# Moving the prologue's small products of a fused attention and feed-forward kernel

## The chip, the cores and the metric

The kernel runs on one core of a Trainium2 chip. The metric is the device time of one execution in microseconds (us), as the median of several runs. TensorE (PE in the rows) multiplies, VectorE (DVE), ScalarE (ACT) and GpSimd (POOL) do the elementwise work, and SyncE (SP) issues most of the transfers.

## The reference

Eight sequences of 1024 tokens with 256 features go through linear attention with 16 heads, a layer norm, a feed-forward net with ternary weights, and another layer norm. Cut to what matters:

```
q = elu(x @ Wq.T + bq) + 1;  k = elu(x @ Wk.T + bk) + 1;  v = x @ Wv.T + bv
KV = einsum('bhsd,bhsm->bhmd', k, v)                  # the state, one per sequence
Z  = 1 / (einsum('bhsd,bhd->bhs', q, k.sum(axis=2)) + 1e-6)
x  = layernorm(x + einsum('bhsd,bhmd,bhs->bshm', q, KV, Z).reshape(...) @ Wo.T + bo)
# ternary(w): s = 1 / mean(|w|);  clip(round(w * s), -1, 1) / s
h  = layer_norm(x) * ln1_g + ln1_b
h  = gelu(h @ ternary(w1).T + b1)
h  = layer_norm(h) * ln2_g + ln2_b
x  = layernorm(x + h @ ternary(w2).T + b2)
```

## The kernel before

**Tiling.** The 8192 tokens are 16 halves of 512 tokens, two to a sequence; a half is four tiles of 128. Every engine has its own program, and semaphores tie the programs together. Each engine works strictly in the order that is written. Halves 0 and 1 are written out, halves 2 to 11 are a loop of five laps, 12 and 13 are written out again, and 14 and 15 are an interleaved tail.

**Precision.** A product with fp32 accuracy is made from two parts (`hi`, rounded to fp32r, and `lo`, the rest). ScalarE makes `hi` (`x_hi`, `hi_parts`), and VectorE makes `lo` (`x_lo`, `lo_parts`).

**A half.** `half(h)` computes the attention and the first feed-forward product of half h, the second product of the half before, and also the queries, keys, values and state of half h + 2. In TensorE's program it goes: `project_q` (column 0) and `project_kv(0)` for half h + 2; four `attend`; `project_kv(1)`; eight turns (transposes) of the attention; `project_q` (column 1); `project_o`; `project_kv(2)` and `(3)`; the state products of tiles 0 and 1; eight turns of z (`turn_z`); the state products of tiles 2 and 3; then `feed_1`.

**The prologue.** Ahead of half 0 stand the queries, keys and values of halves 0 and 1, and their state sum. A key tile goes from TensorE through ScalarE (`keys_values`: copy of v, Relu, Exp) to VectorE (`make_k`), which frees the bank of M. A query column goes likewise through `exps_q` and `make_q`. `make_kv` turns the finished state sum into `kv`, which `attend` needs. Among this stands the preparation of the feed-forward weights:

- `sum_abs`: four reductions of |w1| and |w2| on VectorE, then one 128x2 product with ones on TensorE that sums them over the partitions, and two reciprocals.
- `round_w`, `clip_w`, `floor_w`: three passes of VectorE over each weight, w1 and w2.
- the c1 products: 16 products of w1 with two columns, whose sum with b1 is the bias `b1_all` of the Gelu.
- the w2 row products: 16 products of w2 with the rows `gc2_hi` and `gc2_lo`, in half 0 (`w2_times_rows`), copied by `make_ce_rows` and spread by `spread_rows`.

**Banks.** PSUM has three banks T, two M, two F and one for the state. A use of T may start once the use three earlier has been drained: `pe.wait_ge(t_drained, u - 2)`. Each engine's program counts the same sequence of uses, so a product that moves needs its `tu.take()` moved on all three engines. `sum_state(h, kv_drained, tiles)` waits until that many M tiles have been drained; before, both calls of the prologue wait for all four tiles of their half:

```
            sum_state(Half(1), 2 * NT)
            pe.wait_ge(prep, PREP_TERN1)
```

`prep` is a semaphore that counts VectorE's preparing steps; `PREP_ABS`, `PREP_TERN1`, `PREP_END` and `PREP_TERN2` are its values at |w| summed, w1 and the c1 parts ready, b1 ready and w2 ready.

Of the kernel before, what the change touches and what calls it, by code (L numbers as in the profile page):

```python
# [28 lines left out]
ALU = mybir.AluOpType  # L29
# [19 lines left out]


# [14 lines left out]
def block_kernel(nc, x, x_turned, wq, wkv, wo, w1, w2, vectors, bk, bv, bo, b2, out):  # L65
# [16 lines left out]
    T_PRO, M_PRO, F_PRO = 2, 2 * NT, 2 * EC  # L82
    T_AT, M_AT, F_AT = [T_PRO], [M_PRO], [F_PRO]
    for n in range(NH + 1):
        near, late = n < NH - 2, n >= 1
        T_AT.append(T_AT[n] + NT + EC + OT + NT * late + EC + 2 * (n == 0) + NT)
        M_AT.append(M_AT[n] + (n >= 2) + NT * near + (NT - 1) * late)
        F_AT.append(F_AT[n] + EC * near + HC)
# [12 lines left out]
    def rows_used(h):  # L101

        return T_AT[h.n] + 2 * T_PER * h.lap + NT + EC + (h.n >= 1) + OT
# [15 lines left out]
    with ExitStack() as ctx:  # L119
# [393 lines left out]
        def _(pe):  # L513
# [64 lines left out]
            def attend(h, t, tu):  # L578
# [5 lines left out]
                pe.wait_ge(t_drained, u - 2)  # L584
# [110 lines left out]
            for j in range(HC):  # L695
                for ec in range(EC):
                    mm = pe.matmul(T[bank][:, 2 * j:2 * j + 2], w1_t[:, ec, j * P:j * P + P], c1_parts[:, ec],  # L697
                                   start=(ec == 0), stop=(ec == EC - 1))
            mm.then_inc(t_filled, 1)
            assert tu.k == T_PRO and mu.k == M_PRO and fu.k == F_PRO  # L700

            def w2_times_rows(tu):
# [3 lines left out]
                pe.wait_ge(prep, PREP_TERN2)  # L706
                for j in range(HC):
                    for part in (gc2_hi, gc2_lo):
                        mm = pe.matmul(T[bank][0:2, 0:E], part[:, j], w2_t[:, j],
                                       start=(j == 0 and part is gc2_hi), stop=(j == HC - 1 and part is gc2_lo))  # L710
                mm.then_inc(t_filled, 1)
# [10 lines left out]
            def half(h):  # L722
# [7 lines left out]
                attend(h, 1, tu)  # L730
                if h.n >= 2:
# [3 lines left out]
                attn_drained = tu.first + tu.k  # L735
                if near:
                    project_kv(1, mu)
                    first_keys_drained = mu.first + mu.k
                pe.wait_ge(t_drained, attn_drained)
# [18 lines left out]
                if h.n == 0:  # L758
                    w2_times_rows(tu)
# [3 lines left out]
                if late:  # L763
                    feed_2(h.ahead(-1), 0, mu)
                if near:
# [82 lines left out]
        def _(act):  # L848
# [64 lines left out]
            for c in range(EC):  # L913
                exps_q(Half(0), c, fu)
            for t in range(NT):
                keys_values(Half(0), t, mu)
            tu.take()
            for c in range(EC):
                exps_q(Half(1), c, fu)
            for t in range(2):  # L920
                keys_values(Half(1), t, mu)
            x_hi(Half(2), xt_hi)
            for t in range(2, NT):
                keys_values(Half(1), t, mu)
            weight_hi(2, wo_hi[:], wo_raw)
            tu.take()

            def half(h):
                tu, mu, fu = t_uses(h), m_uses(h), f_uses(h)
                near, late = h.n < NH - 2, h.n >= 1  # L930
                for t in range(NT):
# [7 lines left out]
                for t in range(OT + NT * late + (h.n == 0)):  # L939
# [6 lines left out]
                hi_parts(h_hi_made, ht_hi, tu, scale="g1")  # L946
                if h.n < NH - 3:
# [65 lines left out]
        def _(dve):  # L1013
# [221 lines left out]
            for c in range(EC):  # L1235
                make_q(Half(0), c, fu)
            make_k(Half(0), 0, mu)
            sum_abs(0, w1_raw, 0, HC // 2)
            make_k(Half(0), 1, mu)
            sum_abs(0, w1_raw, HC // 2, HC)  # L1240
            make_k(Half(0), 2, mu)
            sum_abs(1, w2_raw, 0, HC // 2)
            make_k(Half(0), 3, mu)
# [4 lines left out]
            make_q(Half(1), 0, fu)  # L1248
# [15 lines left out]
            make_k(Half(1), 2, mu)  # L1264
            floor_w(w1_raw, w1_t[:].rearrange("p c h -> p (c h)"))
            done(dve.tensor_copy(c1_parts[:, :, 0], vec[:, VEC["c1"][0]:VEC["c1"][0] + EC]))
            make_k(Half(1), 3, mu)
# [3 lines left out]
            assert steps[0] == PREP_TERN1  # L1271
            dve.wait_ge(w_loaded[2], 16)
            weight_lo(2, wo_raw, wo_hi[:], wo_lo[:])
            dve.wait_ge(rows_loaded, 48)
            make_kv(Half(1))
            u, bank = tu.take()
            dve.wait_ge(t_filled, u + 1)
            products = T[bank][:, 0:2 * HC].rearrange("p (j i) -> p j i", i=2)
            done(dve.scalar_tensor_tensor(b1_lo[:], products[:, :, 1], step[:, 0:1],
                                          vec[:, VEC["b1"][0]:VEC["b1"][0] + HC], ALU.mult, ALU.add))  # L1280
            settled()
            dve.scalar_tensor_tensor(b1_all[:], products[:, :, 0], step[:, 0:1], b1_lo[:], ALU.mult,
                                     ALU.add).then_inc(t_drained, 1)
            dve.wait_ge(t_drained, u + 1)
            done(dve.memset(unused[:, 2:3], 0.0))
            assert steps[0] == PREP_END and tu.k == T_PRO
            round_w(1, w2_raw)
            done(dve.tensor_copy(gc2_hi[:], gc2[:]))
            clip_w(w2_raw)
# [27 lines left out]
            def half(h):  # L1317
                tu, mu, fu = t_uses(h), m_uses(h), f_uses(h)
                near, late = h.n < NH - 2, h.n >= 1
                make_attn(h, tu, 0)  # L1320
                if near:
# [4 lines left out]
                if near:  # L1326
                    make_q(h.ahead(2), 0, fu)
                lo_parts(a_hi_made, h.at(EC), at_hi, at_lo, tu)
# [17 lines left out]
                stats_drained = tu.first + tu.k  # L1346
                if h.n == 0:
                    make_ce_rows(tu)
                lo_parts(h_hi_made, h.at(EC), ht_hi, ht_lo, tu, scale="g1")
# [139 lines left out]
PREP_END = 23  # L1489
# [54 lines left out]
```

## Time and profile before

| | us |
|---|---|
| median of 3 runs | 612.71 |
| the three runs | 611.90, 612.71, 616.58 |
| the profiled execution | 616.27 |
| its span (first to last instruction) | 614.6 |
| around the span | 1.67 |
| TensorE busy | 595.6 (97%) |
| VectorE busy | 523.9 (85%) |
| ScalarE and GpSimd busy | 385.5 and 385.4 (63%) |
| mean granted clock of TensorE, share of full | 0.989 |

The span is the time on which the rows stand, and the profiled execution is its span and 1.67 us around it. The profiled execution is 3.56 us above the median and near the slowest of the three runs.

### The profile page before, as it was taken

How to read it: one execution, taken by the hardware profiler on the slowest of the kernel's cores; microseconds unless marked ns; L12 is line 12 of the kernel's file. 1: busy time of each engine (PE TensorE's matmuls, PEld its weight loads, DVE VectorE, ACT ScalarE, POOL GpSimd, SP SyncE). 2: the span in 40 equal slices, each digit the busy share in tenths (PEclk: the TensorE clock that was granted, in tenths of full speed). 3: DMA queues.
4: the chain of work that ended last, by engine and by line, in shares of the span. 5: the costliest groups of instructions: out<-in, count | busy, mean ns of one | idle time of the engine just before them, and what ended most of it. 6: DMA issues, size and time to landing. Idle time of an engine off the chain costs nothing.

```text
span 614.6 us, 12199 instructions
## 1 busy us (share of the span) xinstructions
PE 595.6 (97%) x3898; PEld 530.6 (86%) x3898; DVE 523.9 (85%) x1342; ACT 385.5 (63%) x660; POOL 385.4 (63%) x553
## 2 busy tenths in 40 slices
PE   8899999999999999999999999999999999999995
PEld 6687688998989899898989989898998989997785
DVE  6857787879998789988898799987899978888997
ACT  6616947577684757768475776847667684724661
POOL 1404318369394866939486693957669295798483
PEclk9969999999999999999999999999999999999999
DMA  8401111010302010030201102020110101000002
GB/s 313 151 9 36 35 34 36 1 36 2 103 1 102 0 68 34 0 102 0 102 0 68 34 0 102 0 102 0 68 34 1 70 2 69 1 35 2 34 2 104
DMA packets 8673, 29.09 MB, mean 47 GB/s; under 512 B 1090, under 2 KB 1732, under 8 KB 8388
## 3 DMA queue, kind: packets, MB, share of 16 engines
q1 hardware_dynamic: 8352, 28.45, 13.1%
q10 hardware_dynamic: 292, 0.28, 0.2%
q8 instruction: 16, 0.26, 0.2%
q14 instruction: 13, 0.11, 0.1%
HBM read 20.33 MB, written 8.39 MB: 47 GB/s over the span
## 4 chain that ended last, share of the span: by engine, by line
PE 85%; DVE 8%; ACT 2%; issue 1%; POOL 1%; DMA 1%; SPq 0%; POOLq 0%; DVEq 0%
PE F L622 17%; PE M L643 17%; PE M L557 14%; PE T L519 11%; PE T L598 7%; PE F L543 6%; PE state L572 5%; PE T L586 4%; PE T L530 2%; DVE g_lo L1164 2%; PE M L561 1%; DVE st L1083 1%; DMA xt_raw<-in_x_turned 1%; DVE y L1141 1%; PE T L697 1%
## 5 line engine op out<-in xcount | busy, mean ns | idle before, releaser
L1164 DVE SCALAR_TENSOR_TENSOR g_lo<-g,vec,g_hi 128x512 fp32r<-128x512 f32 x128 | 113.8, 892 | 21.2 <-ACT g_hi L887 20.4
L882 ACT ACTIVATE g<-F,b_all,step 128x512 f32<-128x512 f32 x128 | 99.6, 778 | 51.4 <-PE F L622 51.0
L643 PE MATMUL M<-w_t,g_hi 128*128 128x256 f32 x496 | 124.8, 289 | 1.1 <-DVE g_lo L1164 0.6
L643 PE MATMUL M<-w_t,g_lo 128*128 128x256 f32 x496 | 121.5, 281 | 0.0
L622 PE MATMUL F<-at_hi,w_t 128*128 128x512 f32 x240 | 100.2, 418 | 1.4 <-DVE at_lo L1022 0.9
L643 PEld LDWEIGHTS M<-w_t,g_hi 128*128 128x128 f32 x496 | 93.3, 188 | 3.4 <-DVE g_lo L1164 1.0
L440 POOL TENSOR_TENSOR r<-var,minus_half 128x4 f32<-128x4 f32 x16 | 16.8, 1047 | 126.5 <-DVE var L1117 126.5
L622 PE MATMUL F<-at_lo,w_t 128*128 128x512 f32 x240 | 95.0, 396 | 0.0
L643 PEld LDWEIGHTS M<-w_t,g_lo 128*128 128x128 f32 x496 | 93.6, 189 | 1.2
L887 ACT ACTIVATE g_hi<-g,vec 128x512 fp32r<-128x512 f32 x128 | 89.8, 714 | 0.0
L1083 DVE BATCH_NORM_STATS2 st<-T 128x6 f32<-128x512 f32 x128 | 86.9, 685 | 1.1 <-PE T L519 1.1
L384 POOL TENSOR_TENSOR x_bo<-x_bo,bo_all 128x256 f32<-128x256 f32 x64 | 70.7, 1136 | 15.5 <-DMA x_bo<-in_x 15.4
L519 PE MATMUL T<-ident,g 128*128 128x128 f32 x512 | 74.0, 274 | 2.1 <-DVE st L1083 1.9
L519 PEld LDWEIGHTS T<-ident,g 128*128 128x128 f32 x512 | 60.4, 141 | 16.8 <-ACT g L882 2.7
L869 ACT ACTIVATE v_sb<-M 128x256 f32<-128x256 f32 x64 | 24.4, 382 | 75.9 <-PE M L561 75.8
L415 POOL TENSOR_TENSOR x_e<-x_e,mean_rows 128x256 f32<-128x256 f32 x60 | 56.7, 957 | 0.0
L460 POOL TENSOR_TENSOR x_e<-x_e,e_all 128x256 f32<-128x256 f32 x64 | 47.7, 778 | 11.6 <-DVE e_all L1312 5.8
L622 PEld LDWEIGHTS F<-at_hi,w_t 128*128 128x128 f32 x240 | 45.2, 189 | 9.3 <-ACT g L882 1.6
L622 PEld LDWEIGHTS F<-at_lo,w_t 128*128 128x128 f32 x240 | 45.4, 189 | 6.9
L398 POOL TENSOR_TENSOR r<-var,minus_half 128x4 f32<-128x4 f32 x16 | 16.6, 1036 | 52.8 <-DVE minus_mean L1093 52.8
L853 ACT ACTIVATE at_hi<-T 128x512 fp32r<-128x512 f32 x30 | 16.3, 596 | 53.2 <-PE T L519 53.2
L450 POOL TENSOR_SCALAR x_e<-y,r,shift 128x256 f32<-128x256 f32 x60 | 43.9, 747 | 0.1
(190 smaller groups left out, 1469.9 us busy)
## 6 DMA issues: line engine op xcount, KB each, us to landing
x_bo<-in_x SPq DMA_DIRECT2D x16, 512.0 KB, 3.3
xt_raw<-in_x_turned SPq DMA_DIRECT2D x15, 512.0 KB, 3.7
out<-y SPq DMA_DIRECT2D x15, 512.0 KB, 2.9
g<-in_w SPq DMA_DIRECT2D x2, 1024.0 KB, 8.9
xt_raw<-in_x_turned SPq DMA_DIRECT2D x2, 256.0 KB, 3.7
attn<-in_wkv SPq DMA_DIRECT2D x1, 512.0 KB, 5.1
y<-in_wq ACTq DMA_DIRECT2D x1, 256.0 KB, 3.7
y<-in_wo SPq DMA_DIRECT2D x1, 256.0 KB, 9.2
```

The source lines that it names most:

```text
L384: rows = pool.tensor_tensor(x_bo[:, h.par, t], x_bo[:, h.par, t], bo_all[:], ALU.add)
L415: pool.tensor_tensor(x1_e[:, h.par, t - 1], x1_e[:, h.par, t - 1], mean_rows[:, (t - 1) % 2], ALU.add).then_inc(x1_c_made, 1)
L450: pool.tensor_scalar(x1_e[:, h.par, t], y1[:, t], r1[:, 0, t:t + 1], shift1[:, t:t + 1], ALU.mult, ALU.add).then_inc(x1_made, 1)
L460: pool.tensor_tensor(x1_e[:, h.par, t], x1_e[:, h.par, t], e_all[:], ALU.add).then_inc(x1_e_made, 1)
L519: mm = pe.transpose(T[bank][:, at * P:at * P + P], src, ident[:])
L557: pe.matmul(M[bank][:], xt[:, ec, t * P:t * P + P], w[:, ec], start=(k == 0), stop=False)
L622: mm = pe.matmul(F[bank][:], w1_t[:, ec, j * P:j * P + P], part[:, ec], start=(k == 0), stop=(k == 2 * EC - 1))
L643: mm = pe.matmul(rows[:, 0:E], part[:, h.par, j, t * P:t * P + P], w2_t[:, j], start=(j == 0 and part is g_hi), stop=(j == HC - 1 and part ...
L882: act.activation(g[:, j], F[bank][:], ACT.Gelu, scale=step[:, 0:1], bias=b1_all[:, j:j + 1]).then_inc(gelu_made, 1)
L887: act.activation(g_hi[:, h.par, j], g[:, j], ACT.Identity, scale=vcol("g2", j)).then_inc(g_hi_made, 1)
L1083: dve.bn_stats(st2[:, t, part], T[bank][:]).then_inc(t_drained, 1)
L1164: dve.scalar_tensor_tensor(g_lo[:, h.par, j], g[:, j], vcol("g2", j), f32(g_hi[:, h.par, j]), ALU.mult, ALU.subtract).then_inc(g_lo_made, 1)
```

## The change

Four things move, and no arithmetic is added or left out.

1. **State sums.** TensorE sums the state tile by tile, each tile's products behind a wait for that tile alone. For half 0 this stands ahead of the product that sums |w|. On VectorE `make_k(Half(1), 3)` goes ahead of `floor_w` of w1, and `make_kv` follows `floor_w` directly.
2. **Order at the start.** ScalarE and VectorE take key tiles 0 and 1 of half 0 between its query columns 0 and 1, and the |w| reductions come later. ScalarE makes `x_hi(Half(2))` ahead of the key tiles of half 1.
3. **The c1 products** go from the end of the prologue into half 0, behind its four `attend` and `project_kv(1)`; `project_kv(1)` itself goes between `attend` 1 and 2. The making of b1 (`make_b1`) goes behind `make_q` in half 0, and `clip_w` of w2 goes from ahead of half 0 to behind its first two attention tiles.
4. **The w2 row products** are split: eight stay ahead of `turn_z`, eight go behind it, and `make_ce_rows` goes behind `lo_parts` of h.

```diff
-            sum_state(Half(0), NT)
+            for t in range(NT):
+                sum_state(Half(0), t + 1, (t,))
             pe.wait_ge(prep, PREP_ABS)
...
-            sum_state(Half(1), 2 * NT)
-            pe.wait_ge(prep, PREP_TERN1)
-            u, bank = tu.take()
...
+            for t in range(NT):
+                sum_state(Half(1), NT + t + 1, (t,))
...
                 attend(h, 1, tu)
+                if h.n == 0:
+                    project_kv(1, mu)
...
                 attn_drained = tu.first + tu.k
...
+                if h.n == 0:
+                    w1_times_c1(tu)
                 pe.wait_ge(t_drained, attn_drained)
...
                 if h.n == 0:
-                    w2_times_rows(tu)
+                    rows_u, rows_bank = tu.ahead(EC)
+                    pe.wait_ge(t_drained, rows_u - 2)
+                    pe.wait_ge(prep, PREP_TERN2)
+                    w2_times_rows(rows_bank, range(0, HC // 2))
...
                 h_turned = turn_z(h, tu)
...
+                if h.n == 0:
+                    tu.take()
+                    w2_times_rows(rows_bank, range(HC // 2, HC)).then_inc(t_filled, 1)
```

`w1_times_c1` is the old code behind a wait for its bank:

```
            def w1_times_c1(tu):

                u, bank = tu.take()
                pe.wait_ge(t_drained, u - 2)
                pe.wait_ge(prep, PREP_TERN1)
```

TensorE, from the last key/value tile of half 1 to the first query product of half 2. L572 (now L576) is the state sum, L697 the c1 products. Before:

```order
L561 MATMUL M<-bk_parts,ones_r 128x256
L572 MATMUL state<-v_sb,k_sb 128x129 [waits m_drained]
L572 MATMUL state<-v_sb,k_sb 128x129 x7
L697 MATMUL T<-c_parts,w_t 128x2 [waits prep]
L697 MATMUL T<-c_parts,w_t 128x2 x15
L543 MATMUL F<-xt_hi,wq_hi 128x512 [waits q_made,xt_made]
```

The same place now:

```order
L565 MATMUL M<-bk_parts,ones_r 128x256
L576 MATMUL state<-v_sb,k_sb 128x129 [waits m_drained]
L576 MATMUL state<-v_sb,k_sb 128x129
L576 MATMUL state<-v_sb,k_sb 128x129 [waits m_drained]
L576 MATMUL state<-v_sb,k_sb 128x129
L576 MATMUL state<-v_sb,k_sb 128x129 [waits m_drained]
L576 MATMUL state<-v_sb,k_sb 128x129
L576 MATMUL state<-v_sb,k_sb 128x129 [waits m_drained]
L576 MATMUL state<-v_sb,k_sb 128x129
L547 MATMUL F<-xt_hi,wq_hi 128x512 [waits q_made,xt_made]
```

One wait has become four, and the c1 products are gone from here.

VectorE at the start, from the first query column of half 0 to the sum of |w| (L1217, now L1236, is a reduction of |w|; L1246, now L1266, their sum). Before:

```order
L1030 SCALAR_TENSOR_TENSOR q_t<-F,bq_plus,z 128x512 [waits exp_q_made] x2
L1037 TENSOR_TENSOR k_sb<-exp_k,M 128x256 [waits exp_k_made]
L1217 TENSOR_REDUCE abs_part<-g 128x4 [waits w1_loaded]
L1037 TENSOR_TENSOR k_sb<-exp_k,M 128x256 [waits exp_k_made]
L1217 TENSOR_REDUCE abs_part<-g 128x4 [waits w1_loaded]
L1037 TENSOR_TENSOR k_sb<-exp_k,M 128x256 [waits exp_k_made]
L1217 TENSOR_REDUCE abs_part<-g 128x4 [waits w2_loaded]
L1037 TENSOR_TENSOR k_sb<-exp_k,M 128x256 [waits exp_k_made]
L1217 TENSOR_REDUCE abs_part<-g 128x4 [waits w2_loaded]
L1246 TENSOR_REDUCE abs_sum<-abs_part 128x2 [waits prep]
```

The same place now:

```order
L1049 SCALAR_TENSOR_TENSOR q_t<-F,bq_plus,z 128x512 [waits exp_q_made]
L1056 TENSOR_TENSOR k_sb<-exp_k,M 128x256 [waits exp_k_made] x2
L1049 SCALAR_TENSOR_TENSOR q_t<-F,bq_plus,z 128x512 [waits exp_q_made]
L1236 TENSOR_REDUCE abs_part<-g 128x4 [waits w1_loaded]
L1056 TENSOR_TENSOR k_sb<-exp_k,M 128x256 [waits exp_k_made]
L1236 TENSOR_REDUCE abs_part<-g 128x4 [waits w1_loaded]
L1056 TENSOR_TENSOR k_sb<-exp_k,M 128x256 [waits exp_k_made]
L1236 TENSOR_REDUCE abs_part<-g 128x4 [waits w2_loaded]
L1049 SCALAR_TENSOR_TENSOR q_t<-F,bq_plus,z 128x512 [waits exp_q_made]
L1236 TENSOR_REDUCE abs_part<-g 128x4 [waits w2_loaded]
L1266 TENSOR_REDUCE abs_sum<-abs_part 128x2 [waits prep]
```

The first reduction now stands behind both query columns and two key tiles, and a query column of half 1 stands inside the series.

VectorE around the first attention tiles of half 0 (L1225/L1244 is `round_w`, L1229/L1248 is `clip_w`). Before:

```order
L1279 SCALAR_TENSOR_TENSOR b_lo<-T,step,vec 128x8 [waits t_filled]
L1282 SCALAR_TENSOR_TENSOR b_all<-T,step,b_lo 128x8 [waits prep]
L1285 MEMSET unused 128x1 [waits t_drained]
L1225 TENSOR_SCALAR g<-g,quant 128x2048 [waits prep]
L1288 CAST gc_hi<-gc 128x16
L1229 TENSOR_SCALAR g<-g 128x2048 [waits prep]
L1068 TENSOR_SCALAR den<-T 128x16 [waits t_filled] x2
L1072 RECIPROCAL inv_den<-den 128x16 [waits attn_step] x2
L1075 TENSOR_TENSOR attn<-T,inv_den 128x256 [waits attn_step] x2
L1037 TENSOR_TENSOR k_sb<-exp_k,M 128x256 [waits exp_k_made]
```

The same place now:

```order
L1201 TENSOR_TENSOR wo_lo<-y,wo_hi 128x512 [waits w_hi_made,w_loaded_2]
L1244 TENSOR_SCALAR g<-g,quant 128x2048 [waits prep]
L1087 TENSOR_SCALAR den<-T 128x16 [waits t_filled] x2
L1091 RECIPROCAL inv_den<-den 128x16 [waits attn_step] x2
L1094 TENSOR_TENSOR attn<-T,inv_den 128x256 [waits attn_step] x2
L1248 TENSOR_SCALAR g<-g 128x2048 [waits prep]
L1056 TENSOR_TENSOR k_sb<-exp_k,M 128x256 [waits exp_k_made]
L1087 TENSOR_SCALAR den<-T 128x16 [waits t_filled] x2
```

The wait for the c1 products is gone from here, and the clip stands between the two pairs of attention tiles.

## Rows read from the trace of the kernel before

**Rows 1.** The page: TensorE's granted clock in 40 slices, in tenths of full speed.

```profile
PEclk9969999999999999999999999999999999999999
```

**Rows 2.** Timeline of TensorE: start, duration (us), engine, line, what.

```profile
30.40 2.71 PE L572 MATMUL state<-v_sb,k_sb 128*128 128x129 f32 x16 [1.90 <-DVE k_sb L1037]
32.76 3.55 PE L697 MATMUL T<-c_parts,w_t 128*128 128x2 f32 x16
36.18 0.77 PE L543 MATMUL F<-xt_hi,wq_hi 128*128 128x512 f32 x1
...
45.80 1.04 PE L519 MATMUL T<-ident,attn 128*128 128x128 f32 x8
```

**Rows 3.** Windows of one microsecond; the third number from the end is the granted clock.

```profile
31.00:32.00 1.00, 1.00 (x9) 1.00 (x9) 0.04 (x1) 0.00 (x0) 0.00 (x0) 0.81 0.06 21
32.00:33.00 1.00, 1.00 (x8) 1.00 (x6) 0.00 (x0) 0.00 (x0) 0.00 (x0) 0.50 0.00 0
...
41.00:42.00 1.00, 1.00 (x6) 0.89 (x5) 0.00 (x0) 0.11 (x1) 0.00 (x0) 0.57 0.00 0
```

**Rows 4.** Timeline of TensorE in half 1, where the granted clock is full.

```profile
72.55 0.48 PE L543 MATMUL F<-xt_hi,wq_hi 128*128 128x512 f32 x1
...
75.54 1.55 PE L586 MATMUL T<-kv,q_t 128*128 128x136 f32 x12
```

**Rows 5.** Timeline of the prologue: TensorE, ScalarE and VectorE.

```profile
11.90 0.28 PE L561 MATMUL M<-bk_parts,ones_r 128*128 128x256 f32 x1
...
18.01 0.69 ACT L861 ACTIVATE z<-F,minus_bq 128x512 f32<-128x512 f32 x1 [0.20 <-PE F L543]
...
18.18 1.21 DVE L1217 TENSOR_REDUCE abs_part<-g 128x4 f32<-128x1024 f32 x1
...
19.43 0.17 DVE L1246 TENSOR_REDUCE abs_sum<-abs_part 128x2 f32<-128x16 f32 x1
...
19.65 0.38 PE L687 MATMUL T<-abs_sum,ones 128*128 128x2 f32 x2 [0.27 <-DVE abs_sum L1246]
...
19.90 2.03 PE L572 MATMUL state<-v_sb,k_sb 128*128 128x129 f32 x16
...
21.68 0.72 PE L557 MATMUL M<-wkv_hi,at_hi 128*128 128x512 f32 x2
...
23.49 0.39 ACT L869 ACTIVATE v_sb<-M 128x256 f32<-128x256 f32 x1 [2.72 <-PE M L561]
...
24.73 0.42 DVE L1037 TENSOR_TENSOR k_sb<-exp_k,M 128x256 f32<-128x256 f32 x1 [0.82 <-ACT exp_k L875]
```

**Rows 6.** Timeline of VectorE, from the last key tile to the turned attention.

```profile
29.93 0.41 DVE L1037 TENSOR_TENSOR k_sb<-exp_k,M 128x256 f32<-128x256 f32 x1
...
33.22 0.16 DVE L1048 COPY k_sum<-state 128x2 f32<-128x2 f32 x1 [2.17 <-PE state L572]
...
36.35 0.23 DVE L1279 SCALAR_TENSOR_TENSOR b_lo<-T,step,vec 128x8 f32<-128x8 f32 x1 [1.53 <-PE T L697]
...
37.00 1.29 DVE L1225 TENSOR_SCALAR g<-g,quant 128x2048 f32<-128x2048 f32 x1
...
38.40 1.23 DVE L1229 TENSOR_SCALAR g<-g 128x2048 f32<-128x2048 f32 x1
...
47.06 1.29 DVE L1020 TENSOR_TENSOR at_lo<-T,at_hi 128x512 fp32r<-128x512 f32 x2 [0.79 <-ACT at_hi L853]
```

**Rows 7.** Timeline of VectorE in half 1: a pair of attention tiles, then the query column.

```profile
78.04 0.42 DVE L1068 TENSOR_SCALAR den<-T 128x16 f32<-128x16 f32 x2
...
79.33 0.74 DVE L1030 SCALAR_TENSOR_TENSOR q_t<-F,bq_plus,z 128x512 f32<-128x512 f32 x1
```

**Rows 8.** Timeline of TensorE: z's turning and the first feed-forward product of half 0.

```profile
57.13 1.04 PE L530 MATMUL T<-ident,z 128*128 128x128 f32 x8
...
59.96 0.50 PE L622 MATMUL F<-at_hi,w_t 128*128 128x512 f32 x1 [0.89 <-DVE at_lo L1022]
```

**Rows 9.** The chain of waits: the w2 row products of half 0.

```profile
54.58 1.83 PE T L709 x16
```

More of the change, by code:

```diff
@@ L47, in take, with ahead @@
         self.k += 1
+        return self.first + k, (self.bank + k) % self.banks
+    def ahead(self, n):
+        k = self.k + n
         return self.first + k, (self.bank + k) % self.banks
@@ L930, in half @@
                 near, late = h.n < NH - 2, h.n >= 1
-                for t in range(NT):
+                for t in range(NT + (h.n == 0)):
                     tu.take()
@@ L938, in half @@
                 hi_parts(a_hi_made, at_hi, tu)
-                for t in range(OT + NT * late + (h.n == 0)):
+                for t in range(OT + NT * late):
                     tu.take()
@@ L946, in half @@
                 hi_parts(h_hi_made, ht_hi, tu, scale="g1")
+                if h.n == 0:
+                    tu.take()
                 if h.n < NH - 3:
@@ L1233, in floor_w @@
                 done(dve.tensor_scalar(dst, w, -1.0, None, ALU.max))
-            for c in range(EC):
-                make_q(Half(0), c, fu)
+            make_q(Half(0), 0, fu)
             make_k(Half(0), 0, mu)
+            make_k(Half(0), 1, mu)
+            make_q(Half(0), 1, fu)
             sum_abs(0, w1_raw, 0, HC // 2)
-            make_k(Half(0), 1, mu)
+            make_k(Half(0), 2, mu)
             sum_abs(0, w1_raw, HC // 2, HC)
-            make_k(Half(0), 2, mu)
+            make_k(Half(0), 3, mu)
             sum_abs(1, w2_raw, 0, HC // 2)
-            make_k(Half(0), 3, mu)
+            make_q(Half(1), 0, fu)
             sum_abs(1, w2_raw, HC // 2, HC)
@@ L1264, in _ @@
             make_k(Half(1), 2, mu)
+            make_k(Half(1), 3, mu)
             floor_w(w1_raw, w1_t[:].rearrange("p c h -> p (c h)"))
+            dve.wait_ge(rows_loaded, 48)
+            make_kv(Half(1))
             done(dve.tensor_copy(c1_parts[:, :, 0], vec[:, VEC["c1"][0]:VEC["c1"][0] + EC]))
-            make_k(Half(1), 3, mu)
             settled()
@@ L1270, in _, with make_b1 @@
                                    f32(c1_parts[:, :, 0]), ALU.subtract))
-            assert steps[0] == PREP_TERN1
+            assert steps[0] == PREP_TERN1 and tu.k == T_PRO
             dve.wait_ge(w_loaded[2], 16)
             weight_lo(2, wo_raw, wo_hi[:], wo_lo[:])
[L1274 to L1286, printed above, removed]
-            round_w(1, w2_raw)
-            done(dve.tensor_copy(gc2_hi[:], gc2[:]))
-            clip_w(w2_raw)
+            round_w(1, w2_raw)
+            def make_b1(tu):
+                u, bank = tu.take()
+                dve.wait_ge(t_filled, u + 1)
+                products = T[bank][:, 0:2 * HC].rearrange("p (j i) -> p j i", i=2)
+                done(dve.scalar_tensor_tensor(b1_lo[:], products[:, :, 1], step[:, 0:1],
+                                              vec[:, VEC["b1"][0]:VEC["b1"][0] + HC], ALU.mult, ALU.add))
+                settled()
+                dve.scalar_tensor_tensor(b1_all[:], products[:, :, 0], step[:, 0:1], b1_lo[:], ALU.mult,
+                                         ALU.add).then_inc(t_drained, 1)
+                dve.wait_ge(t_drained, u + 1)
+                done(dve.memset(unused[:, 2:3], 0.0))
+                done(dve.tensor_copy(gc2_hi[:], gc2[:]))
+                assert steps[0] == PREP_END
             def first_half_step(i):
```

51 lines of the change are left out of this document (27 added, 24 removed).

## Prediction

> **What bounds the kernel now.** I read the page first. TensorE is busy for 595.6 us, 97% of the span, and its clock is at nine tenths or more in every slice but the third, where it is at six [rows 1]. So what shortens TensorE's own row of work shortens the kernel, and all that the change moves lies in the first 60 us. I then read TensorE's timeline there for its gaps. Behind the last key tile of half 1 it idles 1.90 us, until VectorE has made that tile's keys, because the whole state sum waits for the fourth tile; then come the state sum and the c1 products, and only at 36.18 the first dense product of half 2 [rows 2]. The windows show the second thing: the granted clock falls from full (2.4 GHz) to half (1.2 GHz) within the microsecond that starts at 31, and comes back within the one that starts at 41 [rows 3]. With 0.81 and 0.57 in the end windows, the low stretch is 0.38 + 9 + 0.86 = 10.2 us. It begins behind the idle 1.90 us and runs through the thin c1 products. At half rate it costs half its length, **5.1 us**. The third gap is 0.89 us ahead of `feed_1`, where TensorE waits for the `lo` part of the turned z [rows 8].
>
> **How the profiled execution stands to the median.** It is 616.27 us, the median is 612.71. Without the low stretch it would be 616.27 - 5.1 = 611.2, close to the fastest run (611.90). I read the spread of the runs as the low stretch being there or not, or short or long. The sum below is made against 616.27 and already contains the return of these 5.1 us; against the median the gain is smaller.
>
> **The change, step by step, at full clock.**
>
> *The start, up to the |w| product.* ScalarE takes key tile 1 when TensorE has filled it at 11.90 + 0.28 = 12.18; a tile takes 1.24 from the start of its v copy to its keys (23.49 to 24.73) [rows 5], so it ends at about 13.4. Query column 1 comes after it: Relu and Exp, 1.3 (twice the 0.65 or so of the Relu at 18.01), then `make_q` 0.65. So VectorE starts its first reduction at 15.35. Then the series of four reductions (the last 1.25 up to the sum, the others 1.13: 1.21 less what overlaps with the next start), two key tiles of 0.33 (0.42, likewise less 0.09) and a query column of 0.65 puts the sum of |w| at 15.35 + 3 x 1.13 + 0.66 + 0.65 + 1.25 = 21.30, where it now stands at 19.43, and the product 0.22 later, at 21.5 instead of 19.65 [rows 5]. On TensorE the key tiles 2 and 3 and the queries of half 1 come about 0.85 earlier, because key tile 0 is made earlier, and the state sum of half 0 (1.78, from 19.90 to 21.68) now runs ahead of the |w| product, from 18.5 to 20.3. TensorE then waits 1.2 us. The key tiles of half 1 start at 21.5 + 0.25 = 21.77, as against 21.68 [rows 5]: **+0.1**. So everything won at the start is lost again in the wait for |w|; behind TensorE's wait the four key/value tiles are queued. If the reductions were hidden it would be a gain of 1.2, and if the exponentials come later, as much of a loss; I take +0.1. VectorE's `round_w` still ends at 24.5, ahead of the keys at 24.8.
>
> *The gap at the state sum.* Three tiles of the sum (0.44 each) need only keys that are there, and run from 28.5, where the idle time of 1.90 begins, to 29.8. The fourth waits for `make_k`, which no longer stands behind `floor_w`. ScalarE delivers the tile at about 29.85, 0.1 earlier than it is now made (29.93), and TensorE's wait ends 0.47 after the keys start [rows 2, 6]: 30.34, and the sum ends at 30.8. Idle time of 1.90 has become 0.57. What is late next is ScalarE's chain for that key tile.
>
> *Up to the attention.* Query column 0 and key tile 0 of half 2 take 75.54 - 72.55 = 2.99 at full clock [rows 4]; that ends at 33.8. `make_kv` must be ready by then: keys 29.85 + 0.33, `floor_w` 1.14 (one pass, bounded by the clip's 1.23), `make_kv` 1.60 (33.22 to 36.35 - 1.53) [rows 6], so at 32.95: covered by 0.8. Then attend 0 and 1 (0.88; three tiles, 12 entries, take 1.55 with their drain [rows 4]), key tile 1 (half of the 2.99, 1.5), attend 2 and 3 (0.88): 37.05.
>
> *The c1 products.* At half clock they take 36.18 - 32.76 = 3.42 [rows 2]. At full clock I take half, **1.71**, since they ran at exactly half clock [rows 3]; both ends are 1.71 and 3.42. TensorE does them from 37.05 to 38.8. They lie beside the second pair of attention tiles: VectorE has c1 parts 0.3, `wo_lo` 0.65 and `round_w` 1.2 behind `make_kv`, so it starts the first pair at 35.1, gives it 1.3, then the clip, 1.16 (at most 1.23), keys 0.33, and the second pair, 1.29 (78.04 to 79.33) [rows 6, 7]: done at 39.2. The turning of the attention starts at **39.4, where it now starts at 45.80** [rows 2], after a wait of 0.6. So the clip, until now in an idle stretch, moves onto the path; without it the wait would be gone. Of the difference of 6.4, 5.1 is the clock and 1.3 the change's own.
>
> The Trainium skill ("TensorE: Matmul & The Clock Gate", section "Back-to-back issue gap") gives some 81 ns per product for narrow streams where weight loads take part; by it the 16 c1 products would be 1.3 us. No row here shows them at full clock, and since they end ahead of the attention, the sum would be the same.
>
> *b1.* `make_b1` is queued ahead of `lo_parts` of the attention and costs 37.00 - 36.35 = 0.65 and a cast of 0.2 [rows 6]. VectorE is free from 39.9, and `lo_parts` starts 1.26 after the turning does (45.80 to 47.06 [rows 2, 6]), at 40.66, but b1 ends at 40.75: **+0.1** for `project_o`. ScalarE's Gelu, which needs b1, is 14 us away.
>
> *w2's row products.* Sixteen take 1.83 [rows 9]. Eight of them go behind the turning of z, 0.92, so z is turned earlier by that and its `lo` part comes earlier. In its cover lie now 0.88 of turns, 0.92 of row products and 0.9 of state products, 2.7 in all against the 2.83 from 57.13 to 59.96 [rows 8]: **-0.9**, and the wait of 0.89 shrinks to 0.1. z's four tiles must be there 0.92 earlier; the last one is just ready, so between 0.7 and 0.9. `make_ce_rows` behind `lo_parts` costs nothing: `spread_rows` comes two products of `feed_1` later (1.9).
>
> Everything behind is in the same order, and moves up as a block. The sum: +0.1 - 6.5 + 0.1 - 0.9 = -7.2, or 616.27 - 7.2 = **609.05**.
>
> *The clock.* This is what the trace of before can't show. In the new order thin work and waits lie at two places: the state sum of half 0 and 1.2 us of waiting (18.5 to 21.5), and attend 2 and 3, the c1 products and 0.6 us of waiting (36.2 to 39.4). Now 1.90 idle and a state sum were followed by the low clock. At the low level 5.7 us of dense work passed, from 36.18 to 41.86, before it was full again [rows 2, 3]. If it falls behind the c1 products, what is left to run slowly is dense work, for at most those 5.7: half of it, less what then waits anyway, 2.6. Both ends: 0 and 2.6. I take **+1.2**, the middle, since half of the runs of before seem to have such a stretch. Forecast: **610.2 us**, 0.4% under the median.
>
> **The rivals.**
>
> *A long low clock, the other side.* The wait for |w| at 20.3 to 21.5 and the c1 stretch each bring the clock down, for 10.2 us in all as it was, and it costs 5.1: 609.05 + 5.1 = 614.2, slower than the median by 1.5. For it speaks that the thin c1 products ran wholly at the low level; against it that no idle time is as long as 1.90. It decides from a single wait of more than some 1.5 us on. The Trainium skill ("TensorE: Matmul & The Clock Gate", section "A second HAM failure mode: psum-queue depth-cycling") says that frequent short idle times between groups of products, behind PSUM banks, make the clock swing; that speaks for this rival. In this trace the wait of 0.89 ahead of `feed_1` left it at full [rows 1, 8]. 10%.
>
> *VectorE becomes the bound in half 0.* If the first attention pair starts later (a late `make_kv`, a slower `round_w`), each microsecond delays the turning by one: some +1.2, or 611.4. 10%.
>
> *It does nothing that it says:* the waits move elsewhere (the last z tile, the |w| product later by 1), and the low stretch was chance: 612.7. 8%.
>
> **How the numbers follow.** The forecast case (609.05 to 611.7) has 72%, the rivals 28%. The 8-in-10 range takes in the sum at full clock with 0.8 to spare and most of the way to the long low clock: 608.2 to 613.2. A measurement here tells about 1% from no change, that is 606.6 or 618.8; no case reaches either, and I leave 5% and 2% for what I haven't seen: faster 0.05, same 0.93, slower 0.02.
>
> **What would show it.** TensorE's state sum of half 1 with a gap under 0.7 and its first dense product at 30.8; the |w| product at about 21.5 with a wait of over 1 us ahead of it; the turning of attention at 39.4 to 41; c1 products at 0.11 each; no wait over 0.2 ahead of `feed_1`; steady halves unchanged. Wrong would be: a low clock that starts at 20 to 22, a `make_kv` later than 33.8, or a median of before that itself never holds the low stretch and falls by over 3 us.

## The result and the profile after

The changed kernel takes **608.71 us** (median of 8 runs, 608.27 to 609.46), the kernel before 612.52 (8 runs, 611.89 to 617.70): ratio 0.9929, interval 0.9908 to 0.9949. So the changed kernel takes 0.7% less; 0.4% less was forecast (610.2). The eight runs of before hold two at 616.58 and 617.70, which lift their median. Against the 611.89 that its runs at full clock take (first experiment) the gain is 3.2 us and not 3.8. One run of the kernel before, in the first experiment, fell into a slow state of the chip (975.19 us at a mean clock of 0.556), and no comparison uses it. The profiled execution takes 609.05 us, with a span of 607.3 and a mean granted clock of 0.998.

The page shows a full clock in every slice, also in the third, where [rows 1] had a six:

```profile
PEclk9999999999999999999999999999999999999999
```

TensorE's timeline now, against [rows 2]: the state sum with its last tile apart, the first dense product of half 2, the c1 products and the turning of the attention.

```profile
28.83 1.50 PE L576 MATMUL state<-v_sb,k_sb 128*128 128x129 f32 x12
30.73 0.71 PE L576 MATMUL state<-v_sb,k_sb 128*128 128x129 f32 x4 [0.40 <-DVE k_sb L1056]
31.20 0.47 PE L547 MATMUL F<-xt_hi,wq_hi 128*128 128x512 f32 x1
...
36.60 1.09 PE L590 MATMUL T<-kv,q_t 128*128 128x136 f32 x8
37.44 1.93 PE L708 MATMUL T<-c_parts,w_t 128*128 128x2 f32 x16
39.24 1.09 PE L523 MATMUL T<-ident,attn 128*128 128x128 f32 x8
```

The idle 1.90 has become 0.40. The c1 products take 39.24 - 37.44 = 1.80, and nothing waits ahead of them or behind them. The turning starts at 39.24 (forecast 39.4).

The windows around the c1 products, against [rows 3]:

```profile
37.00:38.00 1.00, 1.00 (x11) 1.00 (x11) 1.00 (x3) 0.00 (x0) 0.00 (x0) 1.00 0.00 0
38.00:39.00 1.00, 1.00 (x11) 1.00 (x11) 1.00 (x7) 0.00 (x0) 0.00 (x0) 1.00 0.00 0
```

The third number from the end is 1.00: the clock stays at 2.4 GHz.

The |w| product on TensorE and the next key/value tile, against [rows 5], then VectorE, against [rows 6], from the last key tile to the `lo` parts:

```profile
21.94 0.38 PE L693 MATMUL T<-abs_sum,ones 128*128 128x2 f32 x2 [1.24 <-DVE abs_sum L1266]
22.18 0.71 PE L561 MATMUL M<-wkv_hi,at_hi 128*128 128x512 f32 x2
```

```profile
30.26 0.42 DVE L1056 TENSOR_TENSOR k_sb<-exp_k,M 128x256 f32<-128x256 f32 x1 [1.10 <-ACT exp_k L893]
...
36.48 1.22 DVE L1248 TENSOR_SCALAR g<-g 128x2048 f32<-128x2048 f32 x1
...
39.76 0.22 DVE L1302 SCALAR_TENSOR_TENSOR b_lo<-T,step,vec 128x8 f32<-128x8 f32 x1
...
40.56 1.29 DVE L1039 TENSOR_TENSOR at_lo<-T,at_hi 128x512 fp32r<-128x512 f32 x2
```

TensorE waits 1.24 for |w|, as worked out, though the wait begins and ends some 0.4 later (the product at 21.94 instead of 21.5). The last key tile now waits for ScalarE and no longer for a weight's pass. VectorE goes from b1 to the `lo` parts almost without a pause, so b1 is a little on the path.

The turning of z and the first product of `feed_1`, against [rows 8]:

```profile
49.71 1.04 PE L534 MATMUL T<-ident,z 128*128 128x128 f32 x8
...
52.54 0.50 PE L626 MATMUL F<-at_hi,w_t 128*128 128x512 f32 x1
```

The wait of 0.89 ahead of `feed_1` is gone. From there both kernels run in step: `feed_1` comes 59.96 - 52.54 = 7.4 earlier, and the span is 7.3 shorter.

### The profile page after: what moved, and what is told of

Read it like the earlier page. It is cut to its first block, busy times and chain, and to the rows that moved or that the text cites. A ratio compares the mean times of both kernels' runs of the same rounds, so it can differ in the third digit from the quotient of the medians.

```text
span 607.3 us, 12200 instructions
## 1 busy us (share of the span) xinstructions
PE 591.5 (97%) x3898; PEld 527.7 (87%) x3898; DVE 524.2 (86%) x1342; ACT 385.5 (63%) x660; POOL 386.1 (64%) x553
## 4 chain that ended last, share of the span: by engine, by line
PE 86%; DVE 8%; ACT 2%; issue 1%; POOL 1%; DMA 1%; POOLq 0%; DVEq 0%
PE F L626 17%; PE M L647 17%; PE M L561 14%; PE T L523 11%; PE T L602 7%; PE F L547 6%; PE T L590 5%; PE state L576 4%; PE T L534 2%; DVE g_lo L1183 2%; PE M L565 1%; DVE st L1102 1%; DVE abs_part L1236 1%; DMA xt_raw<-in_x_turned 1%; DVE y L1160 1%
```

## The experiments

In all of them "usual" means at a mean clock of 0.996 to 0.999, which is full speed but for the kernel's tail (the changed kernel's trace has 1.00 in its first 595 us and 0.89 in the last 12.3). "Low" means the granted clock of 1.2 GHz, shown as 0.50. The runs of the experiments come from three chips; on each the kernel before ran beside the experiments, and its usual runs have a median of 611.87, 612.12 and 611.89 there.

**The kernel before once more.** No edit.

> The kernel before, once more, to see the granted clock of each of its runs. Theory A (the clock): most of its runs too hold a low stretch in the prologue, only shorter than 10.2 us, so their mean clock is clearly under the changed kernel's 0.996 to 0.999, about 0.993 (a low stretch of 3 to 4 us besides the tail's), and the time is about 612.3 with now and then 616 to 618. Theory B (the waits alone): the usual run has the same mean clock as the changed kernel, 0.996 to 0.999, and the 3.6 us between the usual runs are waits and queue order only.

Measured: 611.85 us (12 runs; 611.82 without the one of 975.19), the same as before (ratio 1.0003, 0.9982 to 1.0023). Nine of the twelve are usual; the others take 613.42 (0.994), 616.73 (0.989) and 975.19. Its profiled execution, 611.88 with a span of 610.2, has no low stretch. Timeline and windows at the place of [rows 2, 3]:

```profile
30.64 2.05 PE L572 MATMUL state<-v_sb,k_sb 128*128 128x129 f32 x16 [1.74 <-DVE k_sb L1037]
32.45 1.93 PE L697 MATMUL T<-c_parts,w_t 128*128 128x2 f32 x16
34.24 0.48 PE L543 MATMUL F<-xt_hi,wq_hi 128*128 128x512 f32 x1
...
37.24 1.55 PE L586 MATMUL T<-kv,q_t 128*128 128x136 f32 x12
...
41.30 1.03 PE L519 MATMUL T<-ident,attn 128*128 128x128 f32 x8
```

```profile
32.00:34.00 2.00, 2.00 (x21) 2.00 (x20) 1.13 (x6) 0.00 (x0) 0.00 (x0) 1.00 0.00 0
```

So the usual run of before holds nearly the same idle stretch (1.74, not 1.90) and the same c1 products, and stays at full clock. Theory A falls, B holds. Over the 79 runs of the kernel before that stood beside the experiments, 59 are usual, with a median of 611.89; 8 lie at 613.2 to 613.9 with a mean clock of 0.994, and 12 at 616.6 to 617.8 with 0.989 or 0.990. The first profiled execution was of the last kind, about one run in seven. So the runs with a low stretch take 1.7 or some 5 us more than the usual ones. The median of all 79 is 612.1 and so holds next to nothing of it.

This trace is the one to set against the changed kernel's. TensorE's waits in the first 60 us, before at full clock and then after:

```profile
PE state L572 <- DVE k_sb L1037: 1.7, 1, 1.7
PE M L557 <- DVE k_sb L1037: 1.3, 2, 1.1
...
PE F L622 <- DVE at_lo L1022: 0.9, 1, 0.9
PE T L586 <- DVE attn L1075: 0.4, 1, 0.4
PE T L687 <- DVE abs_sum L1246: 0.3, 1, 0.3
```

```profile
PE T L693 <- DVE abs_sum L1266: 1.2, 1, 1.2
...
PE M L561 <- DVE k_sb L1056: 0.5, 2, 0.2
PE state L576 <- DVE k_sb L1056: 0.4, 1, 0.4
```

The columns are the total in us, the number of waits and the longest. State sum -1.3, key tiles -0.8, `feed_1` -0.9, attention -0.4, |w| +0.9: together -2.5 of the 2.9 between the spans (610.2 and 607.3).

**The c1 products back at the prologue's end.**

```diff
+            pe.wait_ge(prep, PREP_TERN1)
+            u, bank = tu.take()
+            for j in range(HC):
+                for ec in range(EC):
+                    mm = pe.matmul(T[bank][:, 2 * j:2 * j + 2], w1_t[:, ec, j * P:j * P + P], c1_parts[:, ec],
...
-                if h.n == 0:
-                    w1_times_c1(tu)
...
+            make_b1(tu)
```

> The changed kernel with the c1 products (and b1 behind them) back at the end of the prologue, behind the state sum; the state tile by tile, the start and w2's rows as changed. Theory A: the state sum and the thin c1 products stand next to each other again and the clock falls there in some runs, so the median is 1 to 3 us over the changed kernel's 608.7 and a run now and then at 612 or more, with a mean clock under 0.996. Theory B: c1 takes the same 1.8 us wherever it stands, but at the prologue's end it is not beside VectorE's work on the attention, so TensorE waits there instead: plus 0.5 to 1.8, 609.2 to 610.5, mean clock 0.996 to 0.999.

Measured: 615.53 us (613.95 to 617.23, 6 runs), ratio 1.006 (1.0042 to 1.0078), clock 0.990 to 0.994 in all six. That is 7 us more than the changed kernel, and beyond both forecasts (1 to 3 us, and 0.5 to 1.8). I had overlooked that the c1 parts are now made behind `make_kv`: TensorE waits 2.21 us for them, with the thin products right behind.

```profile
33.75 2.17 PE L703 MATMUL T<-c_parts,w_t 128*128 128x2 f32 x16 [2.21 <-DVE c_parts L1296]
```

```profile
36.00:37.00 1.00, 1.00 (x3) 0.81 (x4) 0.89 (x5) 0.00 (x0) 0.00 (x0) 0.50 0.00 0
37.00:38.00 1.00, 1.00 (x3) 0.78 (x3) 0.98 (x1) 0.00 (x0) 0.00 (x0) 0.50 0.00 0
```

The waits add about 3.6 (2.2 here, 1.4 ahead of the turning), the clock the rest. The mean clock is low in all six runs. In the profiled one the low stretch is 3.4 us long and begins in the window from 35 to 36 (granted clock 0.66), while the thin products run (33.75 to 35.78).

**The same, with the c1 parts made ahead of `make_kv`.**

```diff
-            dve.wait_ge(rows_loaded, 48)
-            make_kv(Half(1))
             done(dve.tensor_copy(c1_parts[:, :, 0], ...))
...
+            dve.wait_ge(rows_loaded, 48)
+            make_kv(Half(1))
```

> The changed kernel with the c1 products back at the prologue's end, but with the c1 parts made ahead of make_kv, so that TensorE waits for them 0.7 to 0.9 us and not 2.2. Theory of the clock: thin products behind some idle time again, so most runs fall to 0.995 or less, at 612 to 614. At full clock it would be 611.0: c1 now ends later than the state sum, and VectorE's attention behind it. Rival: the low clock needs the 2.2 us of waiting, and most runs are at 611.0 with 0.996 or more.

Measured: 612.86 us (610.95 to 614.50, 12 runs), ratio 0.9989 (0.9961 to 1.0016). Three runs are usual, at 610.95 to 611.16, as the sum said; nine are at 0.992 to 0.995 and 612.4 to 614.5. So the low runs come with a wait of 0.70 ahead of the thin products too, though not in every run. In the profiled execution the clock falls some 0.8 us behind the thin products, again for 3.4 us:

```profile
32.51 1.95 PE L703 MATMUL T<-c_parts,w_t 128*128 128x2 f32 x16 [0.70 <-DVE c_parts L1294]
34.31 0.48 PE L547 MATMUL F<-xt_hi,wq_hi 128*128 128x512 f32 x1
```

```profile
34.00:35.00 1.00, 1.00 (x8) 0.92 (x8) 0.94 (x3) 0.00 (x0) 0.00 (x0) 1.00 0.03 8
35.00:36.00 1.00, 1.00 (x5) 0.76 (x4) 0.94 (x3) 0.00 (x0) 0.00 (x0) 0.54 0.00 0
```

**The thin products made twice,** in the changed kernel.

```diff
-                for j in range(HC):
+                for j in tuple(range(HC)) * 2:
```

> The changed kernel with the sixteen c1 products made twice, so 3.6 us of thin products without idle time. If idle time alone matters for the clock: 608.7 + 1.8 = 610.5 in all runs, mean clock 0.996 to 0.999. If the thin products count as idle for the clock: the clock falls behind them in several runs, 612 to 613 there, mean clock 0.994 or less, and the second half of them takes up to 3.6 instead of 1.8.

Measured: 611.73 us (610.09 to 613.56, 12 runs), ratio 0.9978 (0.9958 to 0.9998). Two runs, at 0.998, take 610.1; ten have 0.993 to 0.997 and take 611.0 to 613.6, seven of them at 0.995 or 0.996 and 611.2 to 611.8. The profiled execution, one of the two, has the thirty-two products in 3.57 us at full clock and no idle time beside them:

```profile
36.85 3.72 PE L708 MATMUL T<-c_parts,w_t 128*128 128x2 f32 x32
40.42 1.09 PE L523 MATMUL T<-ident,attn 128*128 128x128 f32 x8
```

So with twice the thin products ten runs take 0.9 to 3.5 us more than the 610.1 of the two, at a lower mean clock; four of the ten, at 0.996 and 0.997, are still inside the band called usual here. No trace of such a longer run was kept, so where in it the clock falls isn't shown.

**The state sum behind one wait,** in the changed kernel.

```diff
-            for t in range(NT):
-                sum_state(Half(1), NT + t + 1, (t,))
+            sum_state(Half(1), 2 * NT)
...
-            make_k(Half(1), 3, mu)
             floor_w(w1_raw, w1_t[:].rearrange("p c h -> p (c h)"))
+            make_k(Half(1), 3, mu)
```

> The changed kernel with the state sum of half 1 behind one wait for all four tiles, and the last key tile behind the first weight's third pass again; c1, the start and w2's rows as changed. The idle time of TensorE at the state sum goes from 0.40 to some 1.7 us. Waits alone: the state sum ends about 2.4 later (33.6 instead of 31.2), VectorE's attention too, 608.7 + 2.4 = 611.1. If an idle stretch alone can bring the low clock, a run or two of the six are 2 to 5 us above that with a mean clock of 0.99 to 0.994; if it takes the thin c1 products behind it, all six have 0.996 to 0.999.

Measured: 610.29 us (609.62 to 610.74, 12 runs), ratio 0.9945 (0.9920 to 0.9970); all twelve at 0.997 or 0.998. The idle stretch is back, but dense products follow the state sum:

```profile
30.43 2.05 PE L576 MATMUL state<-v_sb,k_sb 128*128 128x129 f32 x16 [1.74 <-DVE k_sb L1055]
32.24 0.47 PE L547 MATMUL F<-xt_hi,wq_hi 128*128 128x512 f32 x1
```

Idle time of 1.74 us alone didn't bring the clock down in any of the twelve, while 8 of the 29 runs of before beside them are low. It costs 1.6 to 1.7 us and not the 2.4 expected: the last key tile comes behind one pass only, and TensorE's wait grows by 1.34.

**The state sum by tiles, alone, on the kernel before.**

```diff
-            sum_state(Half(1), 2 * NT)
+            for t in range(NT):
+                sum_state(Half(1), NT + t + 1, (t,))
...
+            make_k(Half(1), 3, mu)
             floor_w(w1_raw, w1_t[:].rearrange("p c h -> p (c h)"))
...
-            make_k(Half(1), 3, mu)
```

> The kernel before with one part alone: the state sum of half 1 tile by tile, and the last key tile ahead of the first weight's third pass. The wait of 1.7 us at the state sum becomes 0.4, but TensorE then waits some 0.9 for the c1 parts, so the gain is 0.6 and not 1.3: 611.3 against 611.9 of the kernel before in its usual run. Theory that the low clock needs one long idle stretch: no run of 613 or more among the six. Rival: the wait has only moved ahead of c1, and a run of 613 to 617 still comes now and then.

Measured: 612.76 us (611.21 to 614.45, 12 runs), ratio 1.0001 (0.9980 to 1.0022), and ten of twelve at 0.992 to 0.995. Two usual runs take 611.2, so at full clock the gain is 0.7 to 0.9 (0.6 was worked out); but the clock falls far more often than in the kernel before, though there is less idle time in all. What has changed is its place: 0.69 us of it now stand right ahead of the thin products, where the state sum stood.

```profile
31.59 1.98 PE L698 MATMUL T<-c_parts,w_t 128*128 128x2 f32 x16 [0.69 <-DVE c_parts L1270]
33.43 0.78 PE L543 MATMUL F<-xt_hi,wq_hi 128*128 128x512 f32 x1
```

```profile
33.00:34.00 1.00, 1.00 (x7) 0.91 (x7) 0.96 (x6) 0.00 (x0) 0.00 (x0) 0.68 0.02 8
34.00:35.00 1.00, 1.00 (x4) 0.81 (x3) 0.90 (x3) 0.00 (x0) 0.00 (x0) 0.50 0.00 0
```

Here the clock falls at the end of the thin products, at about 33.4, and stays low for 3.4 us.

The rival of this run was right that low runs still come, and they come more often, though none takes over 614.5. This part of the change, done alone, makes the kernel no faster.

**The c1 products moved, alone.** The state sum, the start and w2's rows as before.

```diff
                 attend(h, 1, tu)
+                if h.n == 0:
+                    project_kv(1, mu)
...
+                if h.n == 0:
+                    w1_times_c1(tu)
```

> The kernel before with one part alone, the c1 products and project_kv(1) among half 0's attention (with b1 and the clip where the change puts them); state sum, start and w2's rows as before. If the parts add up: 608.7 + 1.5 (state sum) + 1.0 (w2's rows) = 611.2, against 611.9 for the kernel before in its usual run, so this part alone is worth 0.4 to 0.7 at full clock. Theory of the clock: idle time at the state sum is still 1.7 us, but the thin products don't follow it, so no run falls under 0.996, and the runs of 613 to 617 that the kernel before has are gone. Rival (the idle time alone does it): a quarter of the runs at 613 or more.

Measured: 610.94 us (610.29 to 611.61, 12 runs), ratio 0.9962 (0.9937 to 0.9987), all twelve usual, while 10 of the 33 runs of before beside them are low. The profiled execution keeps the idle stretch at the state sum, and the thin products stand 6 us behind it:

```profile
30.70 2.05 PE L576 MATMUL state<-v_sb,k_sb 128*128 128x129 f32 x16 [1.74 <-DVE k_sb L1047]
...
38.76 1.93 PE L706 MATMUL T<-c_parts,w_t 128*128 128x2 f32 x16
```

This part is worth 0.95 at full clock, a little over the expected, and no low run came with it.

**The w2 row products undivided,** in the changed kernel.

```diff
-                    w2_times_rows(rows_bank, range(0, HC // 2))
+                    w2_times_rows(rows_bank, range(0, HC)).then_inc(t_filled, 1)
...
-                    w2_times_rows(rows_bank, range(HC // 2, HC)).then_inc(t_filled, 1)
```

> The changed kernel with all sixteen w2 row products ahead of z's turning, and the copy of the rows ahead of the lo parts. Both theories: the wait of 0.9 us ahead of feed_1 is back and nothing else moves: 608.7 + 0.9 = 609.6. Rival: the wait is taken up later in half 0, at the 1.4 us wait for VectorE's statistics, and the time stays at 608.7.

Measured: 609.74 us (609.21 to 609.92, 6 runs), ratio 0.9961 (0.9949 to 0.9973). The wait is back, 0.9, and it isn't taken up later.

```profile
PE F L626 <- DVE at_lo L1036: 0.9, 1, 0.9
```

**The start in its old order,** in the changed kernel, and **the changed kernel once more**.

```diff
+            for c in range(EC):
+                exps_q(Half(0), c, fu)
+            for t in range(NT):
                 keys_values(Half(0), t, mu)
...
             pe.matmul(T[bank][:, 0:2], ones[:], abs_sum[:], start=True, stop=True).then_inc(t_filled, 1)
+            sum_state(Half(0), NT)
```

ScalarE's `x_hi(Half(2))` stays where the change puts it.

> The changed kernel with the start in its old order: both query columns first, the reductions of |w| between the key tiles, the product that sums |w| ahead of the state sum of half 0. By the prediction's term of +0.1 for the new order the time is 608.6, the same as the changed kernel's; the wait of 1.2 us ahead of the |w| product goes and one of 1.1 us for the first key tile comes. Rival: the new order gains what the earlier key tile gives, and this is 0.5 to 0.9 slower.

> The changed kernel once more, to stand beside the parts on one chip and to see the granted clock of more of its runs. Theory (the low clock needs the thin c1 products next to idle time, and in the changed kernel they have dense work ahead and behind): all runs have a mean clock of 0.996 to 0.999 and lie within 608.2 to 609.5. Rival (it was luck in the first eight runs): one or two runs of 610 to 613 at 0.995 or less.

Measured on one chip: 608.93 us (608.30 to 609.31, 12 runs) with the old start, 608.57 (608.13 to 609.53, 10 runs) with the new one, ratios 0.9926 (0.9901 to 0.9951) and 0.9925 (0.9898 to 0.9951). The medians differ by 0.36, which these runs can't tell from nothing. All 22 runs are usual; with the first eight, the changed kernel is so in 18 of 18. Taken one at a time, the parts are worth 0.95 (c1), 1.6 to 1.7 (state sum), 1.0 to 1.2 (w2's rows) and up to 0.4 (the start). That is 3.6 to 4.3, against 3.2 for the whole, so they don't simply add up.

**Going on: the |w| product one tile later, and then the keys first.** The first moves TensorE's product, the second also puts each key tile of half 1 ahead of a pass over a weight on VectorE.

```diff
+            project_kv(0, mu, at_hi, at_lo)
             pe.wait_ge(prep, PREP_ABS)
...
-            for t in range(NT):
+            for t in range(1, NT):
                 project_kv(t, mu, at_hi, at_lo)
```

```diff
+            make_k(Half(1), 0, mu)
             round_w(0, w1_raw)
-            make_k(Half(1), 0, mu)
+            make_k(Half(1), 1, mu)
             clip_w(w1_raw)
-            make_k(Half(1), 1, mu)
+            make_k(Half(1), 2, mu)
             dve.wait_ge(xt_loaded[0], 32)
             x_lo(Half(2), xt_hi, xt_lo)
-            make_k(Half(1), 2, mu)
```

> The changed kernel with TensorE's product that sums |w| behind the first key/value tile of half 1 instead of ahead of it. If the wait of 1.24 us for |w| is on the path, it goes and the time falls by 0.9 to 1.2, to 607.6. Rival: VectorE then does the first pass over w1 ahead of the first keys, tile 2 of the keys waits for it, and the time stays at 608.7 or rises by up to 0.5.

> The product that sums |w| behind the first key/value tile of half 1, and on VectorE each key tile of half 1 ahead of the pass over a weight that stood before it. Without the second step the new wait was 1.15 us for the first key tile, behind the first pass over w1; it should shrink to nothing, the state sum end some 1.0 earlier than in that kernel, and the time be 607.1. Rival: VectorE's own row of work (three passes, x_lo and make_kv) sets the attention's start, and nothing is gained: 608.1.

Measured: 608.17 us (607.53 to 608.60, 6 runs) for the first, ratio 0.9937 (0.9925 to 0.9949), and **607.32** (607.03 to 607.73, 6 runs) for both, ratio 0.9902 (0.9869 to 0.9935). The first turned the wait for |w| into one for the first key tile, as its rival said, but not wholly:

```profile
24.83 0.73 PE L561 MATMUL M<-wkv_hi,at_hi 128*128 128x512 f32 x2 [1.15 <-DVE k_sb L1057]
```

With the keys first that wait is gone, and the turning comes at 37.91 instead of 39.24:

```profile
22.20 0.28 PE L694 MATMUL T<-abs_sum,ones 128*128 128x2 f32 x2
...
24.11 0.73 PE L561 MATMUL M<-wkv_hi,at_hi 128*128 128x512 f32 x2
...
37.91 1.09 PE L523 MATMUL T<-ident,attn 128*128 128x128 f32 x8
```

This version beats both kernels: its slowest run, 607.73, is faster than the fastest of the changed kernel's 18, 608.13, though they ran on different chips.

## Why the prediction was right or wrong

**The sum by queue order and waits** came out: 609.05, and the profiled execution took 609.05, the median 608.71. To the hundredth that is chance, and in part it is two errors that cancel. The sum took 7.2 off 616.27, of which 5.1 were the return of the clock and 2.1 the change's own. With the full-clock trace of before between them, the spans say 614.6 - 610.2 = 4.4 for the clock and 610.2 - 607.3 = 2.9 for the change. The line below is from the trace of before with the low stretch, where the attention begins.

```profile
41.66 1.65 PE L586 MATMUL T<-kv,q_t 128*128 128x136 f32 x12
```

- *The low stretch* was priced at half its length. The sixteen c1 products took 3.42 at the low clock [rows 2] and 1.79 at full clock, which is 1.9 times and not twice. Query column 0 and key tile 0 of half 2 took 41.66 - 36.18 = 5.48, nearly all of it low, against 2.99 at full clock [rows 4], or 1.8 times. So up to the turning the low clock cost 45.80 - 41.30 = 4.5 and not 5.1, and the change's own part there is 41.30 - 39.24 = 2.1 and not 1.3.
- *The wait for |w|* was put at 1.2 and is 1.24. The term of +0.1 for the start is not settled: the key tile behind the |w| product begins at 22.18 instead of 21.68 [rows 5], so 0.5 later, yet the old order takes 0.36 more in the median.
- *The gap at the state sum:* 0.57 was forecast, it is 0.40.
- *The attention:* 39.4 was forecast, 39.24 measured. The wait of 0.6 behind the c1 products didn't come. In the profiled execution TensorE reached the attention's last tiles 0.4 later than worked out (the |w| product stands at 21.94 and not at 21.5), and VectorE's attention, done at 39.2 as forecast, covered that.
- *The c1 products:* 1.71 was forecast, 1.80 measured. The Trainium skill ("TensorE: Matmul & The Clock Gate", section "Back-to-back issue gap") has 81 ns for products of 128 columns. The 1.3 us for the sixteen is an estimate from it, and these, of 2 columns, took 112 ns each.
- *b1 and w2's rows:* +0.1 and -0.9 as forecast, though the prediction's own figures (a wait of 0.89 shrinking to 0.1) give -0.8; the wait went wholly. Taking back w2's rows cost 1.0 to 1.2 us.

**The step that failed is the clock's term,** +1.2 as the middle of 0 and 2.6. It measured 0: all 18 runs of the changed kernel have 0.996 to 0.999. With it the forecast gain against the median was 2.5 us instead of the measured 3.8; without it the forecast would have been 609.05, against 608.71. I weighed the waits and the thin products by their sum, and put both places of the new order beside the old one. What the runs showed in its place (low runs have a mean clock of 0.995 or less, and the waits are those of one trace of each kernel):

| where | low runs |
|---|---|
| thin c1 products right behind a wait of 0.69 or 0.70 | 19 of 24 |
| the same behind a wait of 2.21 | 6 of 6 |
| idle time of 1.74, then state products, then thin ones (before) | 20 of 79 |
| idle time of 1.74, then state products, then dense ones | 0 of 24 |
| sixteen thin products, with other products on both sides and no wait | 0 of 72 (18 of the changed kernel, 54 of the six kernels that keep them there) |
| thirty-two thin products in that place | 6 of 12 |

The changed kernel's wait of 1.24 ahead of the |w| product, itself of two columns but over in some 0.25 us, left the clock alone too.

**What this doesn't explain** is the long stretch from which the prediction started. The window from 31 to 32 has 0.81 [rows 3], which is full clock up to 31.62 and half behind it. That is 1.2 us into the state sum and 1.1 us ahead of the first thin product (32.76 [rows 2]), so the thin products can't have started it. It stands behind an idle stretch of 1.90, and the three traces that have 1.74 there are at full clock. Whether the 0.16 matter is not shown: no trace of another long run exists. That 0 of 24 runs fell with dense products in that place suggests that the order behind matters for the long kind too. It is not proof: at 12 in 79 as many runs would miss it by chance about one time in fifty, and the cause of its start stays open.

**The reading of the runs before** failed too: "half of the runs of before seem to have such a stretch". It is 20 of 79. One of the prediction's own signs of being wrong came true with it: the median of before doesn't hold the low stretch, and it fell by over 3 us.

**The rivals.** The long low clock (614.2) didn't come. With c1 back at the prologue's end (615.5) the clock did fall, but in its trace for 3.4 us and not 10.2, and its waits make up half of the loss. The deciding point, "a single wait of more than some 1.5 us", was wrong both ways. The Trainium skill ("TensorE: Matmul & The Clock Gate", section "A second HAM failure mode: psum-queue depth-cycling") tells of frequent short idle times between groups of products that make the clock swing. The traces here agree only in part: a wait of 0.7 ahead of thin products came with a low clock in 19 of 24 runs, and waits of 0.40 and 1.24 in the changed kernel, and of 1.74 ahead of the state sum with dense products behind it, left it at full in 18 and 24 runs. VectorE did not become the bound, though by a hair: its attention ends at 39.2, when TensorE is ready. The waits did not merely move. But the third rival was right that the low stretch of the profile was chance.

What stays open is why the same program falls to the low clock in one run and not in the next, what started the long stretch of the first trace, and whether it is the width of the thin products that matters: they were doubled and moved, but never made wider.

## What to carry to other kernels

Look at the granted clock of many runs before reading one profile: here the profile shown was the one run in seven with a long low stretch, and 4.4 us of its span had nothing to do with the median. In this kernel a low clock came most often where sixteen products of two columns stood right behind a wait of 0.7 us or more, though the profile calls TensorE busy in them. With other products on both sides and no wait they left it at full in 72 of 72 runs, so that is the place to try first. A wait removed in one place is worth what its queue then finds: the state sum by tiles alone made the kernel no faster, and with the c1 products out of its way it was worth some 1.6 us.

## What the hardware showed that I had not expected

- Two idle stretches of 1.74 us alike, one followed by state products and then thin ones (low in 20 of 79 runs), one by state products and then dense ones (0 of 24). Yet in the one trace of a long stretch the clock fell in the state sum, ahead of the thin products.
- Less idle time made the low clock more frequent: 0.41 + 0.69 us gave 10 of 12, 1.74 us 20 of 79. The 0.69 stand next to the thin products, the 1.74 stood ahead of the state sum.
- A low stretch comes in sizes: runs of the kernel before lie at 611.9, at 613.2 to 613.9 (mean clock 0.994) and at 616.6 to 617.8 (0.989 or 0.990), and none between. The traces hold stretches of two lengths, 3.4 us (c1 back, c1 back early, state sum alone) and 10.2 us (the first trace of before).
- A low stretch cost less than half its length: the sixteen products of 2 columns took 1.9 times as long at 1.2 GHz as at 2.4 GHz, and a block of mostly 512-column products 1.8 times.
